# The gated-product stage: the last of three products per chunk formed by GpSimd in int32, two quantised tiles kept in PSUM, two PSUM buffers for gate

## The diff under test

GpSimd now also forms the last product (unit 2) of each chunk, between its conversions of units 0 and 1 of the next chunk, from two int32 tiles in SBUF, into int32. VectorE keeps the first two products and all maxima, in a new order. ScalarE writes the quantised up of units 0 and 1 as int32 into two PSUM tensors, and that of unit 2 as int32 into SBUF. The gate tiles rotate through the two PSUM buffers that are left. Semaphores for gated, product and maximum are now one for each unit. In `down` the conversion of a chunk is two instructions, one for the float units and one for the int32 unit.

The diff, cut to its core:

```diff
+MADE = 2
+TAKEN = UNITS - 1
...
-        self.prod = tensor("prod_scratch", [NC, UNITS, P, UW])
+        self.prod = tensor("prod_scratch", [NC, UNITS, P, UW], I32)
...
-            for u in range(UNITS):
+            for u in range(MADE):
                 pe.wait_ge(up_out, UNITS * (NC - 1) + u + 1)
...
-        gated = sb("hd_gated", [P, UNITS, UW], I16)
+        gated_two = sb("hd_gated", [P, TAKEN, UW], I16)
+        gated_last = sb("hd_gated_last", [P, UW], I32)
+        gated = [gated_two[:, 0, :], gated_two[:, 1, :], gated_last[:, :]]
         up_last = sb("hd_up_last", [P, UW])
         up = [w.bridge[:, 0, :], w.bridge[:, 1, :], up_last[:, :]]
-        upq = sb("hd_upq", [P, UNITS, UW], I16)
-        prod = sb("hd_prod", [P, UNITS, UW])
+        upq_last = sb("hd_upq_last", [P, UW], I32)
+        prod = sb("hd_prod", [P, UNITS, UW], I32)
...
+        gate_ps = w.unit_ps[0:MADE]
+        upq = [w.unit_ps[MADE][:, :].bitcast(I32), ps_search[:, :].bitcast(I32), upq_last[:, :]]
...
-                if m and not (isinstance(m.c, int) and m.c == 0):
+                if m:
                     for u in range(UNITS):
-                        wait(pe, gate_done, UNITS * (m.c - 1) + u + 1)
-                        split_products(pe, ps[u], w.ffn[0], xhi, xlo, m.c, u).then_inc(mm_done, 1)
+                        if not (isinstance(m.c, int) and m.c == 0 and u < MADE):
+                            pe.wait_ge(gate_done, UNITS * m.c + u + 1 - MADE)
+                            split_products(pe, gate_ps[slot(m, u)], w.ffn[0], xhi, xlo, m.c, u).then_inc(mm_done, 1)
...
-                        wait(act, prod_done, UNITS * (m.c - 1) + u + 1)
-                        act.activation(upq[:, u, :], up[u], ACT.Copy, scale=w.factor[:, U_INV:U_INV + 1])\
+                        wait(act, prod_done[u], m.c)
+                        act.activation(upq[u], up[u], ACT.Copy, scale=w.factor[:, U_INV:U_INV + 1])\
...
+            def sigmoid_int(m, u):
+                pool.wait_ge(sig_done, UNITS * m.c + u + 1)
+                if u > 0:
+                    pool.wait_ge(gated_done[u - 1], m.c + 1)
+                pool.sem_inc(pool_turn, 1)
+                pool.tensor_scalar(sigq[:, u, :], sig[:, u, :], 65536.0, 1.0, ALU.mult, ALU.mult).then_inc(sigq_done, 1)
+
+            def last_product(s):
+                pool.wait_ge(gated_done[TAKEN], s.c + 1)
+                pool.wait_ge(upq_done, UNITS * (s.c + 1))
+                if not (isinstance(s.c, int) and s.c >= SENT):
+                    wait(pool, stored[TAKEN], 16 * s.c)
+                wait(pool, unit_done[TAKEN], s.c)
+                pool.tensor_tensor(product(s.c, TAKEN), gated[TAKEN], upq[TAKEN], ALU.mult).then_inc(prod_done[TAKEN], 1)
+
             def step(m, s):
                 if m:
-                    for u in range(UNITS):
-                        pool.wait_ge(sig_done, UNITS * m.c + u + 1)
-                        wait(pool, gated_done, UNITS * m.c + u)
-                        pool.sem_inc(pool_turn, 1)
-                        pool.tensor_scalar(sigq[:, u, :], sig[:, u, :], 65536.0, 1.0, ALU.mult, ALU.mult)\
-                            .then_inc(sigq_done, 1)
+                    sigmoid_int(m, 0)
+                if s:
+                    last_product(s)
+                if m:
+                    for u in range(1, UNITS):
+                        sigmoid_int(m, u)
...
+            def gate_times_sigmoid(m, u):
+                dve.wait_ge(sigq_done, UNITS * m.c + u + 1)
+                wait(dve, prod_done[u], m.c)
+                dve.scalar_tensor_tensor(out=gated[u], in0=sigq[:, u, :], scalar=w.factor[:, A_INV:A_INV + 1],
+                                         in1=gate[:, u, :], op0=ALU.mult, op1=ALU.mult).then_inc(gated_done[u], 1)
+
+            def times_up(m, u):
+                dve.wait_ge(gated_done[u], m.c + 1)
+                dve.wait_ge(upq_done, UNITS * m.c + u + 1)
+                if not (isinstance(m.c, int) and m.c >= SENT):
+                    wait(dve, stored[u], 16 * m.c)
+                wait(dve, unit_done[u], m.c)
+                dve.tensor_tensor(product(m.c, u), gated[u], upq[u], ALU.mult).then_inc(prod_done[u], 1)
 
             def step(m, s):
-                for u in range(UNITS):
-                    if m:
-                        dve.wait_ge(sigq_done, UNITS * m.c + u + 1)
-                        wait(dve, prod_done, UNITS * (m.c - 1) + u + 1)
-                        dve.scalar_tensor_tensor(out=gated[:, u, :], in0=sigq[:, u, :],
-                                                 scalar=w.factor[:, A_INV:A_INV + 1], in1=gate[:, u, :],
-                                                 op0=ALU.mult, op1=ALU.mult).then_inc(gated_done, 1)
-                    if u > 0 and m:
-                        find_largest(m.c, u - 1)
-                    if u == 0 and s:
-                        find_largest(s.c, UNITS - 1)
-                    if m:
-                        dve.wait_ge(gated_done, UNITS * m.c + u + 1)
-                        dve.wait_ge(upq_done, UNITS * m.c + u + 1)
-                        if not (isinstance(m.c, int) and m.c >= SENT):
-                            wait(dve, stored[u], 16 * m.c)
-                        wait(dve, unit_done, UNITS * (m.c - 1) + u + 1)
-                        dve.tensor_tensor(product(m.c, u), gated[:, u, :], upq[:, u, :], ALU.mult)\
-                           .then_inc(prod_done, 1)
+                if m:
+                    gate_times_sigmoid(m, 0)
+                if s:
+                    find_largest(s.c, 1)
+                if m:
+                    times_up(m, 0)
+                    gate_times_sigmoid(m, 1)
+                    find_largest(m.c, 0)
+                    times_up(m, 1)
+                if s:
+                    find_largest(s.c, TAKEN)
+                if m:
+                    gate_times_sigmoid(m, TAKEN)
...
-                    act.activation(oint[:, q.s2, :], src, ACT.Copy, scale=w.factor[:, O_INV:O_INV + 1])\
-                       .then_inc(int_done, 1)
+                    act.activation(oint[:, q.s2, 0:TAKEN * UW], src[:, 0:TAKEN * UW].bitcast(F32), ACT.Copy,
+                                   scale=w.factor[:, O_INV:O_INV + 1]).then_inc(int_done, 1)
+                    act.activation(oint[:, q.s2, TAKEN * UW:UNITS * UW], src[:, TAKEN * UW:UNITS * UW],
+                                   ACT.Copy, scale=w.factor[:, O_INV:O_INV + 1]).then_inc(int_done, 1)
```

More of the change, by code:

```diff
@@ L1022, in kept, with kept_all @@
     return w.ints[:, r % 2, at:at + UW]
+def kept_all(w, p):
+    return w.ints[:, p % 2, (p // 2) * UNITS * UW:(p // 2 + 1) * UNITS * UW]
 def loaded(w, slot):
@@ L1042, in hidden @@
         sigq = sb("hd_sigq", [P, UNITS, UW], U16)
-        gated = sb("hd_gated", [P, UNITS, UW], I16)
+        gated_two = sb("hd_gated", [P, TAKEN, UW], I16)
+        gated_last = sb("hd_gated_last", [P, UW], I32)
+        gated = [gated_two[:, 0, :], gated_two[:, 1, :], gated_last[:, :]]
         up_last = sb("hd_up_last", [P, UW])
         up = [w.bridge[:, 0, :], w.bridge[:, 1, :], up_last[:, :]]
-        upq = sb("hd_upq", [P, UNITS, UW], I16)
-        prod = sb("hd_prod", [P, UNITS, UW])
+        upq_last = sb("hd_upq_last", [P, UW], I32)
+        prod = sb("hd_prod", [P, UNITS, UW], I32)
         unit_max = sb("hd_unit_max", [P, UNITS * NC])
         one_max = sb("hd_one_max", [P, 1])
-        ps = w.unit_ps
         ps_search = ctx.enter_context(nc.psum_tensor("ps_search", [P, UW], F32))
+        gate_ps = w.unit_ps[0:MADE]
+        upq = [w.unit_ps[MADE][:, :].bitcast(I32), ps_search[:, :].bitcast(I32), upq_last[:, :]]
         up_in = w.up_in
@@ L1054, in hidden @@
         mm_done, gate_done, sig_done = w.gate_mm_done, sem("hd_gate_done"), sem("hd_sig_done")
-        sigq_done, gated_done, upq_done = sem("hd_sigq_done"), sem("hd_gated_done"), sem("hd_upq_done")
-        prod_done, unit_done, largest_done = sem("hd_prod_done"), sem("hd_unit_done"), sem("hd_largest_done")
+        sigq_done, upq_done, largest_done = sem("hd_sigq_done"), sem("hd_upq_done"), sem("hd_largest_done")
+        gated_done, prod_done, unit_done = ([sem(f"hd_{x}_done{u}") for u in range(UNITS)]
+                                            for x in ("gated", "prod", "unit"))
         pool_turn = sem("hd_pool_turn")
@@ L1074, in first, with slot @@
             return isinstance(m.c, int) and m.c == 0 and u == 0
+        def slot(m, u):
+            return (m.s2 + u) % 2
         def product(c, u):
-            return kept(w, c, u) if isinstance(c, int) and c >= SENT else prod[:, u, :]
+            at = kept(w, c, u) if isinstance(c, int) and c >= SENT else prod[:, u, :]
+            return at if u == TAKEN else at.bitcast(F32)
         @block.sync
@@ L1086, in step @@
                     if s and not (isinstance(s.c, int) and s.c >= SENT):
-                        sp.wait_ge(prod_done, UNITS * s.c + u + 1)
+                        sp.wait_ge(prod_done[u], s.c + 1)
```

(49 more changed lines are left out.)

## The program it belongs to

```
def act_qdq(x):                      # 16 bit, one scale for the whole tensor
    scale = max(max(|x|) / 32767, 1e-12)
    return clip(round(x / scale), -32768, 32767) * scale
x    = act_qdq(x)
up   = act_qdq(x @ dequant(w_up).T)
gate = act_qdq(x @ dequant(w_gate).T)
sig  = round(sigmoid(gate) * 65536) / 65536, clipped
gate = act_qdq(gate * sig)
o    = act_qdq(gate * up)
return o @ dequant(w_down).T
```

## Where the time went without the edit

| what | value |
|---|---|
| median of 3 runs (lowest to highest) | 1723.67 us (1721.87 to 1724.88) |
| profiled execution: its own time, its span | 1724.38 us, 1722.6 us |
| mean granted TensorE clock | 0.968 |
| TensorE, VectorE, ScalarE, GpSimd busy, whole span | 87%, 80%, 60%, 30% |
| from 1085 to 1385 us (inside `hidden`): TensorE, VectorE, ScalarE, GpSimd busy of 300 us | 244.1, 287.5, 270.0, 83.8 us |
| the same stretch, DMA engines' busy share | 0.80 |
| ScalarE, `hidden`: mean of gate to int16, sigmoid, up to int16 | 1.09, 1.15, 1.14 us |
| ScalarE, `hidden`: starts of two gate conversions with no idle time between | 1200.82 and 1204.05 us |
| VectorE, `hidden`, 800 to 1300 us: mean of gate times sigmoid, gated times up, maximum | 1.273, 1.254, 1.205 us |
| `hidden` ends with its last maximum of a unit, begun at | 1445.39 us |

### Its profile

How to read it: one execution, slowest core, us unless ns; L and a number is a source line. 1 busy time by engine, 2 the same in 40 slices (tenths; PEclk the granted TensorE clock), 3 DMA queues, 4 the chain that set the end, 5 groups by cost and what they waited for, 6 DMA issues and landing times. The chain is left out here.

```text
span 1722.6 us, 26418 instructions
## 1 busy us (share of the span) xinstructions
PE 1500.2 (87%) x8182; PEld 898.7 (52%) x8182; DVE 1377.2 (80%) x2121; ACT 1031.7 (60%) x1922; POOL 516.9 (30%) x332
## 2 busy tenths in 40 slices
PE   2579999999998599999999999987778873999998
PEld 1356666666666344444444444433333332888887
DVE  7789999999998477777777777699999997444543
ACT  4659999999998422222222222499999994333332
POOL 3367888888886100000000000022322321000000
PEclk9679999999999799999999999999999996999999
DMA  4103233233332223333333333488888843478886
GB/s 143 36 27 113 101 107 105 106 109 109 112 111 79 105 111 133 146 140 128 125 143 146 123 133 122 160 299 300 302 301 299 277 156 125 131 251 310 311 316 242
DMA packets 100441, 283.87 MB, mean 165 GB/s; under 512 B 18207, under 2 KB 36134, under 8 KB 100262
## 3 DMA queue, kind: packets, MB, share of 16 engines
q1 hardware_dynamic: 76030, 245.62, 39.6%
q10 hardware_dynamic: 18216, 20.85, 3.4%
q0 software_dynamic: 6144, 16.79, 3.3%
HBM read 143.90 MB, written 139.30 MB: 164 GB/s over the span
## 5 line engine op out<-in xcount | busy, mean ns | idle before, releaser
L862 PE MATMUL unit_ps<-x_parts,ffn 128*128 (+1 forms) x1152 | 438.4, 381 | 67.7 <-ACT hd_gate L1130 63.7
L863 PE MATMUL unit_ps<-x_parts,ffn 128*128 (+1 forms) x1152 | 437.4, 380 | 0.0
L864 PE MATMUL unit_ps<-x_parts,ffn 128*128 (+1 forms) x1152 | 437.4, 380 | 0.0
L1161 POOL TENSOR_SCALAR hd_sigq<-hd_sig 128x1024 uint16<-128x1024 f32 x96 | 100.5, 1047 | 764.2 <-ACT hd_sig L1134 544.1
L934 ACT ACTIVATE gu_up<-unit_ps 128x1024 f32<-128x1024 f32 x96 | 98.3, 1024 | 371.4 <-PE unit_ps L864 371.4
L862 PEld LDWEIGHTS unit_ps<-x_parts,ffn 128*128 128x128 f16 x1152 | 112.7, 98 | 238.8 <-ACT hd_gate L1130 81.4
L1300 PE MATMUL dn_ps<-ffn,dn_hi 128*128 128x256 f16 x768 | 210.3, 274 | 14.1 <-DVE dn_lo L1315 14.1
L1301 PE MATMUL dn_ps<-ffn,dn_hi 128*128 128x256 f16 x768 | 210.1, 274 | 0.0
L1302 PE MATMUL dn_ps<-ffn,dn_lo 128*128 128x256 f16 x768 | 210.1, 274 | 0.0
L1278 ACT ACTIVATE dn_int<-x_parts,factor 128x3072 int16<-128x3072 f32 x32 | 91.3, 2855 | 179.5 <-DMA x_parts<-prod_scratch 72.4
L864 PEld LDWEIGHTS unit_ps<-x_parts,ffn 128*128 128x128 f16 x1152 | 112.9, 98 | 134.1 <-issue 1.1
(11 more groups left out here) (175 smaller groups left out, 2901.3 us busy)
## 6 DMA issues: line engine op xcount, KB each, us to landing
up_scratch<-gu_up SPq DMA_DIRECT2D x96, 512.0 KB, 2.6
prod_scratch<-hd_prod SPq DMA_DIRECT2D x72, 512.0 KB, 3.5
x_parts<-prod_scratch SPq DMA_DIRECT2D x24, 1536.0 KB, 8.8
bridge<-up_scratch SPq DMA_DIRECT2D x64, 512.0 KB, 4.4
h_scratch<-h SPq DMA_DIRECT2D x32, 512.0 KB, 2.6
x2t_scratch<-x2t SPq DMA_DIRECT2D x32, 512.0 KB, 2.6
bridge<-x2t_scratch SPq DMA_DIRECT2D x32, 512.0 KB, 3.9
hd_up_last<-up_scratch SPq DMA_DIRECT2D x32, 512.0 KB, 4.5
```

Source lines behind the costliest of these rows:

```text
L862: pe.matmul(ps[:, i * CH:(i + 1) * CH], wa, hi, start=(h == 0), stop=False)
L863: pe.matmul(ps[:, i * CH:(i + 1) * CH], wa, lo, start=False, stop=False)
L864: mm = pe.matmul(ps[:, i * CH:(i + 1) * CH], wb, hi, start=False, stop=(h == KH - 1))
```

## A guess before measuring

The prediction took a loop through GpSimd and VectorE as the bound: 4.7 + 5.8 us, 10.5 to 10.6 a chunk; 0.07 us more a chunk is 2 us over 32 chunks, plus a few tenths: 1726 us, 1698 to 1746 in 8 of 10 cases.

## On the chip

The kernel needs nearly the same time, 0.5% more.

| | before | after the change |
|---|---|---|
| median (lowest to highest), 6 runs each | 1723.49 us (1721.87 to 1724.88) | 1732.4 us (1724.55 to 1739.3) |
| ratio, 95% interval | | 1.005 [1.0031, 1.0069] |
| profiled execution: own time, span (first to last instruction) | 1724.38 us, 1722.6 us | 1734.33 us, 1732.4 us |
| `hidden`: first gate times sigmoid to the last factor | 339.0 us | 344.4 us |
| `down`: the last factor to the end of the span | 274.0 us | 279.3 us |

The kernel became 8.9 us slower, and its runs now lie 15 us apart where they lay 3 us apart. In the two profiled executions half of the loss lies in the stage that was changed, and half in the one behind it; the granted TensorE clock is 0.98 in `down` in both.

What follows compares the result with a forecast made beforehand.

Steps and rivals of the forecast that it cites:

- the loop: Gated-product stage: VectorE's gate times sigmoid, GpSimd's product and conversion of unit 1, back to VectorE; 10.5 to 10.6 us a chunk.
- VectorE sets the pace before: Gated-product stage before the change: VectorE works without a gap, 3.50 us a unit, 10.5 us a chunk, 32 chunks.
- ScalarE would be the next floor: Same stage after the change: ScalarE needs 3.23 us a unit without waits, 9.7 us a chunk, if nothing else came in.
- The product takes 3.4 us: GpSimd's product starts with VectorE's gate times sigmoid on two SBUF tiles, so takes 3.41 us instead of 2.36.
- The half through GpSimd: Loop part: 0.1 us until GpSimd starts, 3.4 product, 1.05 conversion of unit 1, 0.15 handoffs: 4.7 us.
- VectorE's half: Loop part behind the conversion: gate times sigmoid, maximum, product, maximum, gate times sigmoid on VectorE: 5.8 us.
- a few tenths: What the end of the stage and the split conversion in the last stage were to add, in us.
- The way to the other side: Product not held up, 2.4 us; ScalarE sets 9.7 us a chunk; 25 us go, 1699 us; faster by over 0.2%: 0.35.

## Looking back

### Why the prediction was right about the loop and low by 6 us

The prediction was 1726 us, no gain by a loop through GpSimd; the kernel takes 1732.4 us, against 1723.5 before. The main cause of the outcome is that the product which left VectorE runs on GpSimd against VectorE's gate times sigmoid, which reads two SBUF tiles, and while one of the two works the other stands. VectorE has 9.3 us of work a chunk, and a chunk takes 10.33 us at best. With only the second SBUF operand of the first gate times sigmoid replaced by a PSUM tile, the product fell from 3.2 or 3.3 to 2.36 us, the chunk from 10.66 to 10.10 us on the mean (9.66 at best) and the kernel to 1711.65 us. The same blocking, at places where the prediction didn't look for it, and a longer last stage turned the small gain that was left into a loss of 8.9 us.

- **VectorE sets the pace before, ScalarE would be the next floor at 9.7 us a chunk.** Both held as far as the runs go: no run went below 9.7 us a chunk by more than 0.05, and the kernel with one PSUM operand reached 9.66 in its last five chunks.
- **The product takes 3.4 us because it starts with an operation on two SBUF tiles.** The mechanism held, the size was a little high: 3.18 us, in the last chunks 3.33, with 2.35 when unblocked, in int32 as fast as the float operation of the attention stage (2.36). The prediction read this off one pair of rows of another stage, where GpSimd's operation took 3.41 us beside one VectorE operation and 2.36 beside others. The Trainium skill, page "SBUF — State Buffer", section "SBUF: two separate sides", says that a VectorE operation with two SBUF inputs and a GpSimd operation that reads SBUF take a shared pair of ports as a lock, that whoever starts first keeps it for the whole instruction and the other blocks. The traces agree in both directions: 3.18 instead of 2.35 us for GpSimd when second, 2.45 instead of 1.28 us for VectorE when second by 1 us.
- **The loop through both engines is 10.5 to 10.6 us a chunk, 0.07 us longer than before.** It was 10.33, which is 0.14 us shorter than before. The half through GpSimd, from one gate times sigmoid to the next, was set at 4.7 us (0.1 + 3.4 + 1.05 + 0.15 of handoffs) and took 4.54; about 0.04 us lie between the conversion's end and the operation behind it. VectorE's half was set at 5.8 us and took 5.78. So the steady loop alone would have gained 4.6 us over 31 chunks, where the prediction had a loss of 2 us.
- **Nothing else adds up: "a few tenths" for the end of the stage and the split conversion.** This is the step that failed, in two places. First, the prediction used the blocking only against GpSimd. Before the change the conversion of unit 0 of the next chunk waited for VectorE's last gate times sigmoid; now it doesn't (no run put that wait back), and it ran into the last gate times sigmoid of 13 chunks (1.28 us became up to 2.09), 7.6 us in the profiled execution, and the first chunk lost 2.1 us more on its first gate times sigmoid. The conversion was late because ScalarE was: its load of up sat on the SyncE queue behind the store of the last product, which is now formed late, in the next chunk. With that store moved behind the load, two of the thirteen stalls were left and the kernel took 1724.67 us. Second, the last stage is 3.4 us longer on the mean of five traces with the split conversion than on three with one instruction; ScalarE's two instructions take 3.04 us from the start of the first to the end of the second where one took 2.86, and they stand in a chain of store, load, conversion and matrix products. Whether all 3.4 us reach the time is open: the timed runs showed 1.3 to 1.5 us, no more than their own noise.
- **The sum, between the two profiled executions:** +5.3 us in `hidden` (31 loops at 10.33 instead of 10.47 give back 4.6, 320.1 instead of 324.7 us; stalls in the steady loop cost 7.6, the first chunk 2.7, the rest is start and end), +5.3 us in `down`, and 0.8 us less ahead of `hidden`: 9.8 us. That the prediction came within 6.4 us is in part luck: its loop was some 7 us too long over the stage, and that hid nearly half of the 15.6 us of stalls, first chunk and `down` that it had put at a few tenths.
- **The way to the other side, no hold-up by the 16-bit tiles and 1699 us**, did not come: 16-bit tiles block GpSimd just as float tiles do. The experiment that took the hold-up away for one operation gave 1711.65 us, not 1699, since stalls of VectorE's last gate times sigmoid (in 21 chunks) and the longer last stage (276.7 us) remained.

Leaving the rest of the change and giving the last product back to VectorE took 1739.15 us. Two SBUF tiles on either engine collide with the other's work in this schedule; the kernel before nearly avoids it, since most conversions there are released by a gate times sigmoid and so fall, but for their last 0.2 us, into the maximum, which reads one tile. The row of these waits in the kernel before, from 1110 to 1425 us (us in total, times, longest):

```profile
POOL hd_sigq L1161 <- DVE hd_gated L1194: 205.4, 84, 2.4
```

### What to carry to other kernels

Work moved from VectorE to GpSimd counts twice: as GpSimd's own time, and as time in which every two-tile VectorE operation is shut out. So lay the two engines' instructions side by side, and try to place each GpSimd operation where VectorE reads one SBUF tile at most (no run here did that for all of them). What bounds the pace is the chain of waits through both engines, with the blocked time in it, not the busier engine: here 10.33 us a chunk, where VectorE has 9.3 us of work, GpSimd 5.5, and GpSimd's work and VectorE's two-tile operations one behind the other would take 5.5 + 3.6 = 9.1. When one result comes later, look at what stands behind it in the same queue: here a store that waited held back a load, and the load's consumer came late, which led to a collision that the kernel before didn't have.

### What the runs showed of the hardware that had not been expected

- The blocking goes both ways and by who starts first, even by 0.07 us: with GpSimd's product first, VectorE's operation took 3.37 us instead of 1.28 and the product 2.35; with VectorE first by 0.3 us, the product took 3.18 and VectorE's operation 1.28.
- A GpSimd conversion with one input blocks VectorE's two-tile operation as well: 1.04 to 1.05 us of conversion, started 0.05 us ahead, made it 2.06 us. In all these pairs the row of the second one is 0.1 to 0.2 us shorter than the rest of the first one's row and its own free time together, so they overlap by that much in the profile.
- GpSimd's product of two int32 tiles takes 2.35 us for 128 x 1024, the same as its float operations of that size (2.36).
- ScalarE writes an int32 tile to PSUM in 1.10 to 1.12 us and to SBUF in 1.14; VectorE's product with that PSUM tile takes 1.21 us; with two int16 tiles in SBUF it took 1.25 on the mean.
